# Moving the base products of two graph layers out of their projections, destination terms between two main products, and last loads begun in the gates' stage

## The chip, the cores and the metric

The kernel runs on one core of one Trainium2 chip. The metric is the device time of one execution in microseconds (us): the median of the timed runs. A change of 0.2% is 15 us here.

## The reference, cut to what matters

Two blocks, each a graph layer pair and a mixture of experts, act on `x` of 6250 rows and 256 features, with 100,000 edges sorted by destination. All is float32. The first graph part is two attention layers, each with a plain linear term ("base") beside it:

```python
h0 = gat_conv(inputs, src, dst, fc1_w, attn_l1, attn_r1, bias1, H1, D1)      # 8 heads of 32
h1 = jax.nn.relu(h0 + norm * (inputs @ wb0.T + bb0))
h2 = gat_conv(h1, src, dst, fc2_w, attn_l2, attn_r2, bias2, H2, OUT)         # 1 head of 256
cat = jnp.concatenate([inputs, h1], axis=-1)
return h2 + norm * (cat @ wb1.T + bb1)
# gat_conv, for one edge (src, dst):
feat = h @ fc_w.T ; el = (feat * attn_l).sum(-1) ; er = (feat * attn_r).sum(-1)
e = leaky_relu(el[src] + er[dst], 0.2) ; ex = exp(e - m[dst])
rst[dst] = sum(feat[src] * ex) / sum(ex)
```

A later pair of such layers (4 heads, then 1) has no base. The last expert part ends in `out = x + sum over 4 experts of gate * y_expert`, with gates computed from a fifth attention over 131,072 edges with 16 features.

## The kernel before

The 6250 rows are T = 49 tiles of 128. The engines have a queue each and meet at semaphores; each stage below is a block, at whose end all engines wait for one another. The order of work inside a block is the order in which the code is written. The stages around the change, with their names in the trace:

- `layernorm` writes H (the tile `acc`, whose first 256 columns are H).
- `project` (names a1, a2 in the first pair, b1, b2 in the later one). DVE copies rows, PE turns each tile over (L867), ACT copies it to `hT` (L900), PE multiplies it with the feature weights (L877) and, in a1 and a2 only, with base weights (L880; a bias row L882). ACT copies the results out (L911 to L917), SP stores them (L808): the rows of a table in DRAM for the attention, and `base_a` (512 columns: the base of the first layer and the first half of the base of the second) or `base_b` (256 columns). a1 takes one tile a turn, the others two. `L856` are small products at the start of each.
- `attend` (names g1 to g5; g1 and g2 in the first pair). The edges are in groups of G = 8 chunks of 128, 104 groups in g1 to g4, 136 in g5. A ring of 4 (g5: 8) groups holds gathered rows. POOL issues 8 indirect gathers for a group (L997). DVE's turn for group g: `z` from ring and destination terms (L1131 to L1135), the one-hot tile `M` (L1093), its turned form `MT` for group g+2 from a broadcast row of local numbers (L1115), then eight additions of group g-1's sums into `acc` (L1111), then in g1 the scaling of the gathered features (L1149). PE's turn: destination terms of the next group, 8 small products `g_pe<-er,g_MT` (L1055) after a load of 8 tile numbers into registers, then 8 main products `g_po<-g_ring,g_M` (L1080); the sums lie in a ring of 4 PSUM banks, so the 5th to the 8th wait for the additions of the 1st to the 4th. ACT: exponentials, scaling, and the copy `idx` for the gathers three groups ahead (L1005), which waits for all main products of the group before. SP loads the row of group g+2 (L971), as soon as `MT` of group g is made.
- g5 carries the last experts' products as a "side": a helper with its own products, copies and stores between those of the attention.
- `combine` (c1 to c4): DVE alone, 7 tiles at a time: sums over weights, bias, base times norm, then relu or residual. c2 adds two loaded bases first (L1207).
- `gate_scores`: DVE on small tiles. `mix`: for 7 units of 7 tiles, ACT issues the loads of four experts' results (`m_y`, 896 KB each, two buffers), DVE adds gate times result (L1982), SP stores.

Of the kernel before, what the change touches and what calls it, by code (L numbers as in the profile page):

```python
# [28 lines left out]
P = 128  # L29
N = 6250  # L30
D = 256
# [52 lines left out]
def loop(eng, turns, body, *steps, peel=False):  # L84
# [5 lines left out]
    end = turns - 1 if peel else turns  # L90
# [7 lines left out]
    if peel:  # L98
        body(end)
# [548 lines left out]
class Base:  # L648


    def __init__(self, weights, bias, out):
        self.weights, self.bias, self.out, self.n = weights, bias, out, out.shape[1]


# [106 lines left out]
def project(c, name, K, h, w_t, w_nat, attn_dram, heads, table, base=None):  # L761
# [5 lines left out]
    nb = base.n if base else 0  # L767
    W = 1 if nb > D else 2
# [5 lines left out]
    nout = 3 + (1 if one else 0) + (1 if base else 0)  # L774
    nf = D + 2 * heads
    with ExitStack() as ctx:
# [7 lines left out]
        if nb:  # L784
            wb, bstage = sb("wb", [P, 2, nb]), sb("bstage", [P, 2, W, nb])
            bias = sb("bias", [1, nb]) if base.bias is not None else None
        ps_t = [c.ps(f"{name}pt{i}", [P, W, D], ctx) for i in range(2)]
        ps_f = [c.ps(f"{name}pf{i}", [P, W, 512], ctx) for i in range(2)]
        ps_b = [c.ps(f"{name}pb{i}", [P, W, nb], ctx) for i in range(2)] if nb else None
        nload = 16 * (3 + (1 if nb else 0) + (1 if nb and bias is not None else 0))  # L790
        with nc.Block() as block:

            @block.sync
            def _(sp):
# [3 lines left out]
                if nb:  # L798
                    sp.dma_start(wb[:], base.weights.rearrange("(c p) n -> p c n", p=P)).then_inc(s_w, 16)
                    if bias is not None:  # L800
                        sp.dma_start(bias[:], base.bias).then_inc(s_w, 16)
                per = 32 if nb else 16

                def store(u, s, i):
                    nt = in_unit(u, W)
                    for out, staged in ((table, stage), (base.out, bstage)) if nb else ((table, stage),):
                        sp.wait_ge(s_out, (u + 1) * nout)
                        sp.dma_start(out[at(u * W * P, nt * P), :].rearrange("(t p) n -> p t n", p=P), staged[:, s, 0:nt, :]) \  # L808
                            .then_inc(s_store[s], 16)
                tiles(store, sp, U)  # L810
                for s in range(2):
                    sp.wait_ge(s_store[s], per * ((U + 1 - s) // 2))
# [37 lines left out]
            def _(pe):  # L850
# [19 lines left out]
                def tile(t, s, i):  # L870
# [3 lines left out]
                    for n in range(in_unit(t, W)):  # L874
# [3 lines left out]
                        if nb:  # L878
                            for k in range(2):
                                mm = pe.matmul(ps_b[s][:, n, :], turned[k], wb[:, k, :], start=(k == 0), stop=(k == 1 and bias is None))  # L880
                            if bias is not None:
                                mm = pe.matmul(ps_b[s][:, n, :], K.ones[0:1, :], bias[:], start=False, stop=True)  # L882
# [4 lines left out]
            def _(act):  # L887
# [7 lines left out]
                def turned(t, s, i):  # L895
                    act.wait_ge(s_hT, t + 1)
                    if not early(t):
                        act.wait_ge(s_mm, t - 1)
                    nt = in_unit(t, W)
                    act.copy(hT[:, s, 0:nt], ps_t[s][:, 0:nt]).then_inc(s_hTc, 1)  # L900

                def tile(t, s, i):
# [3 lines left out]
                    if not early(t):  # L906
                        act.wait_ge(s_store[s], i * (32 if nb else 16))
# [8 lines left out]
                    if nb:  # L916
                        ins += [act.copy(bstage[:, s, 0:nt], ps_b[s][:, 0:nt])]  # L917
# [6 lines left out]
def attend(c, name, K, edges, table, heads, F, er, acc, side=None):  # L924
# [19 lines left out]
    with ExitStack() as ctx:  # L944
# [7 lines left out]
        ps_w = ps_weights[:, 0:G * heads].rearrange("p (g h) -> p g h", g=G)  # L952
        if narrow_:
            ps_eo = [c.ps(f"{name}{x}", [P, 512], ctx) for x in ("pe", "po")]
            ps_e = 2 * [ps_eo[0][:, 0:G * 2 * heads].rearrange("p (g h) -> p g h", g=G)]
            ps_o = [ps_eo[1][:, k * 64:k * 64 + nr] for k in range(G)]
# [1160 lines left out]
```

## Time and profile before

| what | us |
|---|---|
| median of 3 runs | 7597.09 (7590.83 to 7598.55) |
| the profiled execution: its own time | 7586.69 |
| its span | 7585.0 |
| PE, DVE, POOL busy | 5640.5, 4583.9, 4316.8 |

The span is what the trace covers from first to last instruction. The busy sums of a page are averages over stages: a stage is read from a window of its own, and from the rows that say what ended an engine's idle time ("[idle before <-releaser]"). A start and a length in us stand at the front of each row of a timeline; merged rows have a count (x8). A float32 product shows as two matmul records.

### The profile page before, as it was taken

What the parts mean: (1) busy time and instruction counts of PE and PEld (TensorE: products, weight loads), DVE (VectorE), ACT (ScalarE), POOL (GpSimd) and SP (SyncE); (2) the same over time, 40 slices, a digit from 0 to 9 for tenths busy, and PEclk for the clock granted to TensorE, in tenths of its full rate; (3) what the DMA queues carried; (4) which work ended last, traced back from release to release, by engine and by line L of the source; (5) the groups of instructions that cost most, each with busy time, mean ns of one, the idle gap of its engine ahead of it and who ended that gap; (6) DMA issues with size and microseconds to landing.
All of it is one profiled execution on the core that took longest, in us unless ns stands there. A gap on an engine that the chain in (4) does not pass through costs nothing. (4 is left out here: it accounts for less than half of the span.)

```text
span 7585.0 us, 112583 instructions
## 1 busy us (share of the span) xinstructions
PE 5640.5 (74%) x24534; PEld 4332.7 (57%) x24535; DVE 4583.9 (60%) x10407; ACT 2373.9 (31%) x8027; POOL 4316.8 (57%) x4558
## 2 busy tenths in 40 slices
PE   5687887578778734991777786788777389999992
PEld 2355555466566632661655564666665377777772
DVE  3288888736666664735577777466666445555546
ACT  3244444232222211331444443422222123223220
POOL 0177777247777602003677775477776077777771
PEclk9878878687777757995777877777777589999985
DMA  3244444344444422211444443444444032222256
GB/s 138 90 135 134 135 134 134 96 135 132 132 132 132 117 69 96 72 56 52 131 133 133 133 133 94 124 132 132 132 132 110 12 78 54 57 52 57 52 56 176
DMA packets 448690, 802.93 MB, mean 106 GB/s; under 512 B 98141, under 2 KB 255570, under 8 KB 446974
## 3 DMA queue, kind: packets, MB, share of 16 engines
q0 software_dynamic: 200032, 468.97, 25.7%
q1 hardware_dynamic: 222958, 306.62, 12.8%
q10 hardware_dynamic: 25536, 25.69, 1.0%
q14 instruction: 127, 1.04, 0.0%
q8 instruction: 37, 0.61, 0.0%
HBM read 698.63 MB, written 103.53 MB: 106 GB/s over the span
## 5 line engine op out<-in xcount | busy, mean ns | idle before, releaser
L997 POOL DMA_INDIRECT g_ring<-table,g_idx x3328 | 3148.9, 946 | 1042.7 <-issue 989.5
L1080 PE MATMUL g_po<-g_ring,g_M 128*128 128x257 f32 (+3 forms) x8832 | 2735.6, 464 | 817.0 <-DVE acc L1111 388.1
L1080 PEld LDWEIGHTS g_po<-g_ring,g_M 128*128 128x128 f32 x8832 | 1854.6, 241 | 1518.3 <-DVE acc L1111 561.6
L1111 DVE TENSOR_TENSOR acc<-acc,g_po 128x257 f32 (+2 forms) x3328 | 1414.3, 425 | 632.8 <-DVE acc L1111 411.7
L997 POOL DMA_INDIRECT g_ring<-tab_s,g_idx x1088 | 1027.2, 944 | 352.4 <-issue 323.5
L1055 PEld LDWEIGHTS g_pe<-er,g_MT 128*128 128x128 f32 x6720 | 994.7, 231 | 220.7 <-issue 197.5
L1055 PE MATMUL g_pe<-er,g_MT 128*128 x6720 | 974.0, 280 | 92.4 <-issue 46.3
L1033 ACT ACTIVATE g_ring<-g_ring 128x32 f32<-128x32 f32 (+1 forms) x3328 | 772.9, 321 | 6.8
L1115 DVE TENSOR_TENSOR g_MT<-g_row,g_pc 128x1024 f32<-128x1024 bf16 x562 | 681.2, 1212 | 17.3 <-issue 7.5
L1131 DVE TENSOR_TENSOR g_z<-g_ring,g_pe 128x32 f32<-128x32 f32 (+2 forms) x552 | 102.5, 186 | 953.1 <-DMA g_ring<-table,g_idx 532.8
L1093 DVE TENSOR_TENSOR g_M<-g_pc,e1dst_cols 128x512 f32<-128x512 f32 x848 | 545.9, 686 | 7.6 <-ACT g_pc L1009 5.4
L1024 ACT ACTIVATE g_M<-g_M,g_wt 128x128 f32<-128x128 f32 x1664 | 508.7, 388 | 21.5 <-ACT g_wt L1020 4.5
L1026 ACT ACTIVATE g_pw<-g_z 128x32 f32<-128x32 f32 (+1 forms) x344 | 72.0, 209 | 1225.4 <-DVE g_z L1135 1224.7
L1005 ACT COPY g_idx<-e1src_cols 128x8 int32 (+1 forms) x428 | 84.0, 197 | 1157.5 <-PE g_po L1080 1094.7
L1924 PE MATMUL v_ph<-v_xT,v_w1s 128*128 128x384 f32 (+1 forms) x1088 | 412.7, 528 | 15.7 <-ACT v_xT L1944 15.7
L1111 DVE TENSOR_TENSOR agg<-agg,g_po 128x21 f32 x1088 | 192.7, 177 | 353.0 <-PE g_po L1080 216.7
L1933 PE MATMUL v_py<-v_w2s,v_hT 128*128 128x256 f32 x1568 | 377.5, 391 | 0.0
L1149 DVE TENSOR_TENSOR g_ring<-g_ring,g_pw 128x64 f32<-128x64 f32 (+2 forms) x688 | 369.1, 578 | 0.4 <-issue 0.2
L1662 POOL DMA_INDIRECT b_y<-slot_out,b_idx x49 | 66.9, 1366 | 517.0 <-DVE b_idx L1679 503.5
L1933 PEld LDWEIGHTS v_py<-v_w2s,v_hT 128*128 128x128 f32 x1568 | 292.3, 193 | 35.2
L1055 PEld LDWEIGHTS g_pe<-ad,g_MT 128*128 128x128 f32 x2192 | 277.2, 199 | 36.8 <-issue 17.6
L1924 PEld LDWEIGHTS v_ph<-v_xT,v_w1s 128*128 128x128 f32 x1088 | 215.2, 214 | 139.9 <-issue 28.0
(374 smaller groups left out, 4728.5 us busy)
## 6 DMA issues: line engine op xcount, KB each, us to landing
g_row<-e1locals SPq DMA_DIRECT2D x424, 256.0 KB, 3.4
g_ring<-table,g_idx POOLq DMA_INDIRECT x3328, 2.8
g_row<-e2locals SPq DMA_DIRECT2D x138, 256.0 KB
m_y<-y_dram ACTq DMA_DIRECT2D x28, 896.0 KB, 10.8
y_dram<-v_ys SPq DMA_DIRECT2D x64, 384.0 KB
g_ring<-tab_s,g_idx POOLq DMA_INDIRECT x1088, 2.4
base_a<-a_bstage SPq DMA_DIRECT2D x49, 256.0 KB, 2.0
c_ld<-base_a SPq DMA_DIRECT2D x14, 896.0 KB, 5.2
```

The lines of the kernel that those rows point to most:

```text
L997: pool.indirect_dma_start(out=ring[:, r, k, 0:width], out_offset=None, in_=table, in_offset=bass.IndirectOffsetOnAxis(ap=idx[:, r, k:k + 1 ...
L1024: act.activation(M[:, r % MB, k, :], M[:, r % MB, k, :], ACT.Copy, scale=wt[:, r % 2, k, :]).then_inc(s_sc, 1)
L1033: act.activation(f, f, ACT.Copy, scale=ring[:, r, k, F + h:F + h + 1]).then_inc(s_sa, 1)
L1055: mm = pe.matmul(ps_e[b][:, k, :], MT[:, b, k, :], er[:, at(ids[k]), 0:2 * heads].rearrange("p a h -> p (a h)"), start=True, stop=True)
L1080: pe.matmul(ps_o[k][:, 0:nr], M[:, r % MB, k, :], ring[:, r, k, 0:nr], start=True, stop=True).then_inc(s_main, 1)
L1093: v.tensor_tensor(M[:, m, 4 * half:4 * half + 4, :], numbers.unsqueeze(1).to_broadcast([P, 4, P]), cols, ALU.is_equal).then_inc(s_M, 1)
L1111: v.tensor_tensor(a, a, ps_o[k][:, 0:nr], ALU.add).then_inc(s_add, 1)
L1115: v.tensor_tensor(MT[:, b].rearrange("p k e -> p (k e)"), row[:, b].rearrange("p k e -> p (k e)"), own_number.to_broadcast([P, G * P]), AL ...
L1131: st(v.tensor_tensor(zb, ring[:, r, :, el:el + heads], ps_e[b][:, :, 0:heads], ALU.add))
L1149: v.tensor_tensor(f, f, ps_w[:, hs, :].unsqueeze(3).to_broadcast([P, mid, heads, F // heads]), ALU.mult).then_inc(s_sc, 1)
L1924: mm = pe.matmul(self.ps_h[f % 2][:, 0:w], self.w1s[:, e, k, f * P:(f + 1) * P], self.xT[:, k, 0:w], start=(k == 0), stop=(k == 1))
L1933: mm = pe.matmul(self.ps_y[t // 2][:, t % 2, :], self.hT[:, f, t * P:(t + 1) * P], self.w2s[:, e, f, :], start=(f == 0), stop=(f == NF - 1))
```

## The change

The helper class `Base` goes. `project` in the first pair makes no base product any more, takes two tiles a turn in a1 too, and stores the turned tiles (`turned_x`, `turned_h`) in DRAM, 256 KB a turn. A new side, `Beside`, makes the base products inside g1 and g2, one tile for every two groups (49 tiles): SP fetches a turned tile (g1: one of 128 KB, g2: two), PE makes 3 products of 256 columns (g1) or 5 (g2), the last of them the bias row, ACT copies, SP stores 128 KB. The base of the second layer is now one sum, so c2 loads and adds one array. In g1 to g4 PE makes the destination terms of group g+2 between the 4th and the 5th main product of group g; in g1 and g2 they have one PSUM bank and wait for `z` of group g+1. `mix` becomes `Mixing` with three buffers and no loop; its first three units' loads are issued by SP at the start of the gates' stage.

```diff
-def project(c, name, K, h, w_t, w_nat, attn_dram, heads, table, base=None):
+def project(c, name, K, h, w_t, w_nat, attn_dram, heads, table, keep=None):
...
-    W = 1 if nb > D else 2
+    W = 2
...
                 def store(u, s, i):
                     nt = in_unit(u, W)
-                    for out, staged in ((table, stage), (base.out, bstage)) if nb else ((table, stage),):
-                        sp.wait_ge(s_out, (u + 1) * nout)
-                        sp.dma_start(out[at(u * W * P, nt * P), :].rearrange("(t p) n -> p t n", p=P), staged[:, s, 0:nt, :]) \
-                            .then_inc(s_store[s], 16)
+                    if keep is not None:
+                        sp.wait_ge(s_hTc, u + 1)
+                        sp.dma_start(keep[at(u * W, nt), :, :].rearrange("t p d -> p t d"), hT[:, s, 0:nt, :]).then_inc(s_keep[s], 16)
+                    sp.wait_ge(s_out, (u + 1) * nout)
+                    sp.dma_start(table[at(u * W * P, nt * P), :].rearrange("(t p) n -> p t n", p=P), stage[:, s, 0:nt, :]) \
+                        .then_inc(s_store[s], 16)
                 tiles(store, sp, U)
...
-                        if nb:
-                            for k in range(2):
-                                mm = pe.matmul(ps_b[s][:, n, :], turned[k], wb[:, k, :], start=(k == 0), stop=(k == 1 and bias is None))
-                            if bias is not None:
-                                mm = pe.matmul(ps_b[s][:, n, :], K.ones[0:1, :], bias[:], start=False, stop=True)
...
                     act.wait_ge(s_hT, t + 1)
                     if not early(t):
                         act.wait_ge(s_mm, t - 1)
+                        if keep is not None:
+                            act.wait_ge(s_keep[s], turn_of(t, s, i) * 16)
...
-                    if nb:
-                        ins += [act.copy(bstage[:, s, 0:nt], ps_b[s][:, 0:nt])]
...
+        ps_terms = [c.ps(f"{name}pe{i}", [P, 512], ctx) for i in range(1 if side else 2)]
+        ps_e = [x[:, 0:G * 2 * heads].rearrange("p (g h) -> p g h", g=G) for x in (2 * ps_terms)[0:2]]
...
-                    if narrow_:
+                    if side:
...
                 dest_terms(0, 0)
+                if not narrow_:
+                    dest_terms(1, 1)
                 def turn(i):
                     for r in range(R):
                         g = i * R + r
-                        if side:
+                        if narrow_:
                             side.tensor(pe, i, r, 0)
-                        dest_terms(g + 1, (r + 1) % 2)
-                        if side:
+                            dest_terms(g + 1, (r + 1) % 2)
                             side.tensor(pe, i, r, 1)
                         for k in range(G):
+                            if not narrow_ and k == 4 and not (isinstance(g, int) and g + 2 > NG):
+                                dest_terms(g + 2, r % 2)
...
+                        if side and not narrow_:
+                            side.tensor(pe, i, r, 0)
+                loop(pe, TURNS, turn, peel=side.PEEL if side else 1)
...
+        free = acc[:].rearrange("p t f -> p (t f)")
+        o, q = (free[:, k * T * 16:(k + 1) * T * 16].rearrange("p (t n) -> p t n", n=16) for k in range(2))
...
                 sp.dma_start(cs[:], consts.partition_broadcast(P)).then_inc(s_ld, 16)
+                for j in range(mixing.BUFS):
+                    mixing.load(sp, j)
...
+class Beside:
...
+    PEEL = 3
...
+    def tile(self, i, r):
+        j = i * 2 + r // 2
+        return j, not (isinstance(j, int) and j >= T)
+    def fetch(self, sp, j, b):
+        for n, source in enumerate(self.turned):
+            sp.dma_start(self.hT[:, b, n].rearrange("p k m -> p (k m)"), source[at(j), :, :].rearrange("t p d -> p (t d)")).then_inc(self.s_in[b], 16)
+    def loads(self, sp):
+        for n, source in enumerate(self.weights):
+            sp.dma_start(self.w[:, n], source.rearrange("(c p) n -> p c n", p=P)).then_inc(self.s_ld, 16)
+        sp.dma_start(self.b[:], self.bias).then_inc(self.s_ld, 16)
+        for b in range(2):
+            self.fetch(sp, b, b)
+    def store(self, sp, i, r):
+        j, real = self.tile(i, r)
+        if r % 2 == 0 or not real:
+            return
+        b = r // 2
+        sp.wait_ge(self.s_out, j + 1)
+        sp.dma_start(self.out[at(j * P, P), :], self.stage[:, b]).then_inc(self.s_store[b], 16)
+        if not (isinstance(j, int) and j + 2 >= T):
+            self.fetch(sp, j + 2, b)
...
+    def tensor(self, pe, i, r, part):
+        j, real = self.tile(i, r)
+        if r % 2 or part or not real:
+            return
+        b, n = r // 2, len(self.turned)
+        if isinstance(j, int) and j == 0:
+            pe.wait_ge(self.s_ld, 16 * (len(self.weights) + 1))
+        else:
+            pe.wait_ge(self.s_out, j)
+        pe.wait_ge(self.s_in[b], (i + 1) * 16 * n)
+        for m in range(n):
+            for k in range(2):
+                pe.matmul(self.ps[:, 0:D], self.hT[:, b, m, k, :], self.w[:, m, k, :], start=(m == 0 and k == 0), stop=False)
+        pe.matmul(self.ps[:, 0:D], self.K.ones[0:1, :], self.b[:], start=False, stop=True).then_inc(self.s_mm, 1)
+    def scalar(self, act, i, r):
+        j, real = self.tile(i, r)
+        if r % 2 == 0 or not real:
+            return
+        b = r // 2
+        act.wait_ge(self.s_mm, j + 1)
+        if not (isinstance(i, int) and i == 0):
+            act.wait_ge(self.s_store[b], i * 16)
+        act.copy(self.stage[:, b], self.ps[:, 0:D]).then_inc(self.s_out, 1)
...
+class Mixing:
...
+    C, BUFS = 7, 3
+    def __init__(self, c, y_dram, ctx):
+        self.y_dram = y_dram
+        self.y = c.sb("m_y", [P, self.BUFS, EXPERTS2, self.C, D], F32, ctx)
+        self.s_y = [c.sem(f"m_y{s}") for s in range(self.BUFS)]
+    def load(self, eng, j):
+        for e in range(EXPERTS2):
+            eng.dma_start(self.y[:, j % self.BUFS, e], self.y_dram[e, j * self.C * P:(j + 1) * self.C * P, :].rearrange("(t p) d -> p t d", p=P)) \
+                .then_inc(self.s_y[j % self.BUFS], 16)
+    def run(self, c, X, gates, out):
+        nc, C, NE = c.nc, self.C, EXPERTS2
+        s_dve, s_out = c.sem("m_dve"), c.sem("m_out")
         with nc.Block() as block:
             @block.scalar
             def _(act):
-                def seven(j, s, i):
-                    if not early(j):
-                        act.wait_ge(s_dve, (j - 1) * NE * C)
-                    for e in range(NE):
-                        act.dma_start(y[:, s, e], y_dram[e, at(j * C * P, C * P), :].rearrange("(t p) d -> p t d", p=P)).then_inc(s_y[s], 16)
-                tiles(seven, act, T // C)
+                for j in range(self.BUFS, T // C):
+                    act.wait_ge(s_dve, (j - self.BUFS + 1) * NE * C)
+                    self.load(act, j)
             @block.vector
             def _(v):
-                def seven(j, s, i):
-                    v.wait_ge(s_y[s], (i + 1) * 16 * NE)
+                for j in range(T // C):
+                    v.wait_ge(self.s_y[j % self.BUFS], (j // self.BUFS + 1) * 16 * NE)
                     for e in range(NE):
                         if e:
                             v.wait_ge(s_dve, j * NE * C + e * C)
-                        for t in range(C):
-                            o = X[:, at(j * C + t), :].rearrange("p a d -> p (a d)")
-                            v.scalar_tensor_tensor(o, y[:, s, e, t, :], gates[:, at(j * C + t), e], o, ALU.mult, ALU.add).then_inc(s_dve, 1)
-                tiles(seven, v, T // C)
+                        for t in range(j * C, (j + 1) * C):
+                            v.scalar_tensor_tensor(X[:, t, :], self.y[:, j % self.BUFS, e, t % C, :], gates[:, t, e:e + 1], X[:, t, :],
+                                                   ALU.mult, ALU.add).then_inc(s_dve, 1)
...
-                table8, Base(a["w_base"], a["b_base"], base_a))
+                table8, keep=turned_x)
         make_columns(c, K, e1)
         exact_shifts(c, "x1_", K, e1, table8, 8, D, K.er)
-        attend(c, "g1_", K, e1, table8, 8, D, K.er, acc)
-        combine(c, "c1_", K, acc, 8, H, a["L0_gnn_bias1"], (base_a[:, 0:D],), relu=True, degree=True)
+        attend(c, "g1_", K, e1, table8, 8, D, K.er, acc,
+               Beside(K, "s1_", (turned_x,), (a["w_base"][:, 0:D],), a["b_base"][:, 0:D], base_a))
+        combine(c, "c1_", K, acc, 8, H, a["L0_gnn_bias1"], (base_a,), relu=True, degree=True)
         project(c, "a2_", K, H, a["L0_gnn_fc2_wT"], a["L0_gnn_fc2_w"], a["attn_a2"], 1,
-                table1, Base(a["w_base2"], None, base_b))
+                table1, keep=turned_h)
         exact_shifts(c, "x2_", K, e1, table1, 1, D, K.er)
-        attend(c, "g2_", K, e1, table1, 1, D, K.er, acc)
-        combine(c, "c2_", K, acc, 1, X, a["L0_gnn_bias2"], (base_a[:, D:2 * D], base_b), residual=True)
+        attend(c, "g2_", K, e1, table1, 1, D, K.er, acc,
+               Beside(K, "s2_", (turned_x, turned_h), (a["w_base"][:, D:2 * D], a["w_base2"]), a["b_base"][:, D:2 * D], base_b))
+        combine(c, "c2_", K, acc, 1, X, a["L0_gnn_bias2"], (base_b,), residual=True)
...
-        gate_scores(c, K, hg, ad, agg, a["gate_norm"], gates)
-        mix(c, X, gates, y_dram, out)
+        mixing = Mixing(c, y_dram, ctx)
+        gate_scores(c, K, hg, ad, agg, a["gate_norm"], gates, mixing, acc)
+        mixing.run(c, X, gates, out)
```

SP in the loop of g1, before: from the loop's head (`g1_row` is the row load, `g1_MT` counts the turned forms made).

```order
L92 UNCONDITIONAL_BRANCH
L92 ISA
L971 ISA [waits g1_MT]
L971 DMA g1_row<-e1locals 128x1024
L971 ISA [waits g1_MT]
L971 DMA g1_row<-e1locals 128x1024
```

The same place in the changed kernel (`s1_out` counts ACT's copies of the side's result; `s1_hT` is the fetched turned tile):

```order
L959 ISA [waits g1_MT]
L959 DMA g1_row<-e1locals 128x1024
L1865 ISA
L1866 ISA [waits s1_out]
L1866 DMA base_a<-s1_stage 128x256
L1850 ISA
L1850 DMA s1_hT<-turned_x 128x256
L959 ISA [waits g1_MT]
L959 DMA g1_row<-e1locals 128x1024
```

A store and a fetch now stand after every second row load, and the wait for `s1_out` stands ahead of the next two row loads.

PE in g1, before: the end of a group's main products (`g1_po3` is the 8th) and what follows.

```order
L1079 REGISTER_ALU [waits g1_sa]
L1080 MATMUL g1_po3<-g1_ring,g1_M 128x265 [waits g1_add]
L1045 ISA
L1045 TENSOR_LOAD e1ids_row
L1053 REGISTER_ALU [waits g1_z]
L1055 ISA [waits g1_MT]
L1055 MATMUL g1_pe0<-er,g1_MT 128x16
```

The changed kernel at the same place, the end of an even group's main products:

```order
L1070 MATMUL g1_po3<-g1_ring,g1_M 128x265 [waits g1_add]
L1892 REGISTER_ALU
L1893 ISA [waits s1_out]
L1896 MATMUL s1_ps<-s1_w,s1_hT 128x256 [waits s1_in0]
L1896 MATMUL s1_ps<-s1_w,s1_hT 128x256
L1897 MATMUL s1_ps<-s1_b,ones 128x256
L1062 ISA
L1069 ISA [waits g1_sc]
L1070 MATMUL g1_po0<-g1_ring,g1_M 128x265 [waits g1_add]
```

And between its 4th and 5th main product:

```order
L1062 REGISTER_ALU
L1070 MATMUL g1_po3<-g1_ring,g1_M 128x265 [waits g1_add,g1_sc]
L1032 ISA
L1032 TENSOR_LOAD e1ids_row
L1040 REGISTER_ALU [waits g1_z]
L1042 ISA [waits g1_MT]
L1042 MATMUL g1_pe0<-er,g1_MT 128x16
```

The terms (`g1_pe0`) moved from behind the 8th main product to behind the 4th, and the three side products (`s1_ps`) stand behind the 8th of each even group.

## Rows read from the trace of the kernel before

**Rows 1.** the page, section 1: busy time of each engine

```profile
PE 5640.5 (74%) x24534; PEld 4332.7 (57%) x24535; DVE 4583.9 (60%) x10407; ACT 2373.9 (31%) x8027; POOL 4316.8 (57%) x4558
```

**Rows 2.** line L997's gathers on POOL, whole trace: count, duration ns

```profile
L997 POOL DMA_INDIRECT g_ring<-table,g_idx x3328: 940/947/1191, 348.1 to 5845.7; - x196
```

**Rows 3.** windows: PE, PEld, DVE, ACT, POOL busy us, clock, DMA share, GB/s

```profile
800.00:900.00 100.00, 78.41 (x324) 57.08 (x323) 80.95 (x161) 41.06 (x190) 75.63 (x81) 0.82 0.50 134
7300.00:7400.00 100.00, 92.70 (x529) 82.46 (x527) 51.21 (x176) 27.31 (x62) 75.62 (x81) 0.83 0.79 52
```

**Rows 4.** timeline of the first projection (start, length us): PE's tile, ACT's last copy

```profile
94.89 3.58 PE L856 MATMUL a_pf<-a_fold,a_wn 128*128 128x8 f32 x16 [56.91 <-DVE a_fold L834]
...
202.38 0.44 PE L867 MATMUL a_pt<-ident,a_rows 128*128 128x128 f32 x2
...
205.39 1.12 PE L882 MATMUL a_pb<-a_bias,ones 1*128 1x512 f32 x2
...
206.44 0.44 PE L867 MATMUL a_pt<-ident,a_rows 128*128 128x128 f32 x2
...
300.04 0.62 ACT L917 COPY a_bstage<-a_pb 128x512 f32<-128x512 f32 x1
```

**Rows 5.** timeline of the second and fourth projection: PE's first, ACT's last

```profile
1484.14 3.57 PE L856 MATMUL a_pf<-a_fold,a_wn 128*128 128x1 f32 x16 [76.87 <-DVE a_fold L834]
...
1586.56 0.42 ACT L917 COPY a_bstage<-a_pb 128x256 f32<-128x256 f32 x1
...
4738.13 3.58 PE L856 MATMUL b_pf<-b_fold,b_wn 128*128 128x1 f32 x16 [37.19 <-DVE b_fold L834]
...
4799.95 0.19 ACT L915 COPY er<-b_pf 128x1 f32<-128x1 f32 x1
```

**Rows 6.** timeline of DVE over one group of the first attend

```profile
800.05 0.22 DVE L1131 TENSOR_TENSOR g_z<-g_ring,g_pe 128x64 f32<-128x64 f32 x1 [0.53 <-DMA g_ring<-table,g_idx]
...
801.91 1.21 DVE L1115 TENSOR_TENSOR g_MT<-g_row,g_pc 128x1024 f32<-128x1024 bf16 x1
...
807.89 1.81 DVE L1149 TENSOR_TENSOR g_ring<-g_ring,g_pw 128x768 f32<-128x768 f32 x2
809.89 0.22 DVE L1131 TENSOR_TENSOR g_z<-g_ring,g_pe 128x64 f32<-128x64 f32 x1 [0.20 <-DMA g_ring<-table,g_idx]
```

**Rows 7.** timeline of PE over the same group

```profile
803.52 2.65 PE L1080 MATMUL g_po<-g_ring,g_M 128*128 128x265 f32 x8 [1.08 <-DVE acc L1111]
806.79 1.95 PE L1055 MATMUL g_pe<-er,g_MT 128*128 x16 [0.63 <-issue]
808.97 3.67 PE L1080 MATMUL g_po<-g_ring,g_M 128*128 128x265 f32 x8 [0.23 <-DVE g_ring L1149]
```

**Rows 8.** landing of DMAs: row loads of the first attend; all base_b stores

```profile
DMA to landing us min/median/max: 3.2/3.4/3.8
...
base_b<-a_bstage SPq DMA_DIRECT2D x24, 256.0 KB, 2.5
```

**Rows 9.** timeline of DVE over one group of the second attend

```profile
2017.20 1.21 DVE L1115 TENSOR_TENSOR g_MT<-g_row,g_pc 128x1024 f32<-128x1024 bf16 x1
...
2025.38 0.17 DVE L1131 TENSOR_TENSOR g_z<-g_ring,g_pe 128x8 f32<-128x8 f32 x1 [2.20 <-DMA g_ring<-table,g_idx]
```

**Rows 10.** timeline of the second combine

```profile
2664.07 2.02 DVE L1207 TENSOR_TENSOR c_ld<-c_ld 128x1792 f32<-128x1792 f32 x1 [1.64 <-DMA c_ld<-base_b]
```

**Rows 11.** timeline of the gates' stage and the mix, and one stretch of it

```profile
7443.59 0.34 SPq L1815 DMA_DIRECT2D u_cs<-in_gate_norm  x1
...
7470.15 87.44 ACTq L1970 DMA_DIRECT2D m_y<-y_dram  x28
7483.28 23.01 DVE L1982 SCALAR_TENSOR_TENSOR X<-m_y,gates,X 128x256 f32<-128x256 f32 x56 [13.63 <-DMA m_y<-y_dram]
...
7566.48 11.55 DVE L1982 SCALAR_TENSOR_TENSOR X<-m_y,gates,X 128x256 f32<-128x256 f32 x28 [3.65 <-DMA m_y<-y_dram]
...
7475.00:7480.00 5.00, 0.00 (x0) 0.00 (x0) 0.00 (x0) 0.00 (x0) 0.00 (x0) 0.50 1.10 348
```

More of the change, by code:

```diff
@@ L81, in leave, with loop @@
         self.base, self.n = 0, before + turns * period
-def loop(eng, turns, body, *steps, peel=False):
+def loop(eng, turns, body, *steps, peel=0):
     before = [s.n for s in steps]
@@ L89, in loop @@
     periods = [s.n - b for s, b in zip(steps, before)]
-    end = turns - 1 if peel else turns
+    end = turns - peel
     if end > 1:
@@ L97, in loop, with turn_of @@
         s.leave(end, b, p)
-    if peel:
-        body(end)
+    for i in range(end, turns):
+        body(i)
+def turn_of(t, s, i):
+    return t // 2 if isinstance(t, int) else i + (1 - s)
 def early(t):
@@ L773, in project @@
     s_rows = sem("rows")
-    nout = 3 + (1 if one else 0) + (1 if base else 0)
+    s_keep = [sem("keep0"), sem("keep1")]
+    nout = 3 + (1 if one else 0)
     nf = D + 2 * heads
@@ L783, in project @@
         vm = sb("vm", [P, 2])
-        if nb:
-            wb, bstage = sb("wb", [P, 2, nb]), sb("bstage", [P, 2, W, nb])
-            bias = sb("bias", [1, nb]) if base.bias is not None else None
         ps_t = [c.ps(f"{name}pt{i}", [P, W, D], ctx) for i in range(2)]
         ps_f = [c.ps(f"{name}pf{i}", [P, W, 512], ctx) for i in range(2)]
-        ps_b = [c.ps(f"{name}pb{i}", [P, W, nb], ctx) for i in range(2)] if nb else None
-        nload = 16 * (3 + (1 if nb else 0) + (1 if nb and bias is not None else 0))
+        nload = 16 * 3
         with nc.Block() as block:
@@ L906, in tile @@
                     if not early(t):
-                        act.wait_ge(s_store[s], i * (32 if nb else 16))
+                        act.wait_ge(s_store[s], i * 16)
                     nt = in_unit(t, W)
@@ L982, in turn @@
                             side.store(sp, i, r)
-                loop(sp, TURNS, turn, peel=bool(side))
+                loop(sp, TURNS, turn, peel=side.PEEL if side else 0)
                 if side:
-                    side.store(sp, TURNS, 1)
                     side.stored(sp)
@@ L999, in turn @@
                                 in_offset=bass.IndirectOffsetOnAxis(ap=idx[:, r, k:k + 1], axis=0)).then_inc(s_gat[r], 16)
-                loop(pool, TURNS, turn, peel=bool(side))
+                loop(pool, TURNS, turn, peel=side.PEEL if side else 0)
             @block.scalar
@@ L1039, in turn @@
                             side.scalar(act, i, r)
-                loop(act, TURNS, turn, peel=bool(side))
+                loop(act, TURNS, turn, peel=side.PEEL if side else 0)
             @block.tensor
@@ L1081, in turn @@
                                       start=True, stop=True).then_inc(s_main, 1)
-                loop(pe, TURNS, turn, peel=bool(side))
+                        if side and not narrow_:
+                            side.tensor(pe, i, r, 0)
+                loop(pe, TURNS, turn, peel=side.PEEL if side else 1)
             @block.vector
@@ L1154, in turn @@
                             side.vector_results(v, i, r)
-                loop(v, TURNS, turn, st, peel=bool(side))
+                loop(v, TURNS, turn, st, peel=side.PEEL if side else 0)
                 ids = load_ids(NG - 1)
@@ L1873, in stored @@
     def stored(self, sp):
+        self.store(sp, self.UNITS, 1)
         sp.wait_ge(self.s_store, 16 * self.UNITS * self.NE)
@@ L1952, in scalar @@
                 act.activation(self.hT[:, f, 0:w], self.ps_h[f % 2][:, 0:w], ACT.Gelu, bias=self.b1s[:, e, f:f + 1]).then_inc(self.s_act, 1)
-def mix(c, X, gates, y_dram, out):
-    nc = c.nc
-    C, NE = 7, EXPERTS2
-    s_y, s_dve, s_out = [c.sem("m_y0"), c.sem("m_y1")], c.sem("m_dve"), c.sem("m_out")
-    with ExitStack() as ctx:
-        y = c.sb("m_y", [P, 2, NE, C, D], F32, ctx)
+class Mixing:
[11 more added lines that the diff above has]
+        s_dve, s_out = c.sem("m_dve"), c.sem("m_out")
         with nc.Block() as block:
```

60 lines of the change are left out of this document (37 added, 23 removed).

## The prediction, made before the changed kernel was run

> **What bounds the kernel now.** The page shows no engine above 74% [rows 1], but that is an average over stages, so I read windows of 100 us first. In every window inside the five attends POOL is busy 75.6 us, whatever else runs: at a DMA share of 0.50 and, in the fifth, at 0.79 [rows 3]. One gather takes 0.947 us [rows 2]; 0.947/0.756 makes 1.25 us from gather to gather, 10.0 us for a group of eight, 1040 us for the 104 groups of one attend. The reader is to see a queue that never waits for another engine. So in the attends only what slows POOL's chain counts, and nothing that PE saves there shortens them. The timeline of DVE says how near the next bound is: in g1 a turn runs from z to z in 9.84 us, the idle time before the next z is 0.20 (0.53 at the one before) and ends with a gather's landing [rows 6]. DVE's own turn is 9.64 us and so has 0.36 us to spare in 10.0. In g2 the idle time before z is 2.2 us [rows 9]. The other stages are bound by one engine each: the first projection by PE, tile after tile without a pause [rows 4]; the combines by DVE; the mix first by its loads, which DVE awaits for 13.6 us and again for 3.65 us before the last unit [rows 11].
>
> **The change, part by part.** The sum is made against the profiled execution (7586.7 us, span 7585.0), 10.4 us under the median of 7597.1; I add the difference to that median.
>
> First projection. From PE's first small product at 94.89 to the end of ACT's last copy at 300.66 it takes 205.8 us; one tile takes 206.44 - 202.38 = 4.06 [rows 4]. The fourth projection is the same code without base and with two tiles a turn: 4738.13 to 4800.14, 62.0 us [rows 5]. The gain is 143.8 us at most. Off it: eight heads instead of one make the products 272 columns wide instead of 258, about 1 us in all; and the turned tiles are now stored. A turn of the fourth projection takes about 2.2 us, and ACT may overwrite `hT` only once its store has landed. A store of 256 KB issued right behind a table store lands in 2.5 us [rows 8]. From ACT's last copy of a turn: SP's two issues 0.6, landing 2.5, the next `hT` copy 0.6, the copies out 0.8: 4.5 us for two turns, just above 2 x 2.2. With 530 KB a turn in flight I take 2.4 a turn, 5 us more over 25 turns. Gain 137.5; bounds 115 (3.1 us a turn) and 143.
>
> Second projection. 1484.14 to 1586.98 is 102.8 us, less 62.0 is 40.8 [rows 5], less 5 for the stores: 36; bounds 20 and 41.
>
> Second combine. Seven additions of 2.02 us (2.05 with the gap) go, and the wait of 1.64 us for base_b [rows 10]: 16.
>
> Gates and mix. From 7470.15 to the end are 114.9 us. At the start of the gates' stage (7443.6) 12 loads of 0.92 MB can begin; at 348 GB/s [rows 11] all 11 MB are there by about 7477, the first unit long before 7470. Later units need 4.6 MB each, 13 us, but with three buffers 24 us in hand. DVE then sets the pace: seven units of 11.55 us, some 0.1 between, and the last 7.0 us from DVE's end to the span's end as now: 88.6. Gain 26; I take 25, since SP's twelve issues may hold the end of the gates' stage a little. Bounds 12 (loads set the pace) and 27.
>
> Terms between the 4th and 5th product. In mid-attend they earn nothing, as POOL sets the pace. At the end of g1 to g4 there is one set of terms less ahead of the last main products; 1.95 us each at most 8 together [rows 7], half of it likely taken back by the terms in the group before: 3, bounds 0 and 8. What hides the moved terms: four products end about 2.7 us after z (they begin 0.9 ahead of it and take 3.67), the terms 0.25 + 1.95 later at 4.9, the last four at 0.5 each at 6.9, where they ended at 6.1 before [rows 7]. DVE adds the fifth at about 5.6, so it waits 0.1 at most. Gains: 137.5 + 36 + 16 + 25 + 3 = 217.5.
>
> The sides in g1 and g2: this is where I expect the loss. Their products lie in PE's idle time. But SP is one queue, and its order in the loop is: two row loads, wait for `s1_out`, store, fetch, two row loads. The row load behind the wait is that of group 4i+4, which DVE needs for MT in turn 4i+2, while ACT's copy that SP waits for comes only in turn 4i+1, behind all main products of group 4i. Before, the row load was issued two turns ahead. Count from z of turn 4i+1 in g1: main products end at 6.9; three products of 256 columns, each half of the 512-column product of 1.12 us [rows 4], 8.5; ACT's copy 0.42 [rows 5], 9.0; two issues of SP, 0.34 and the gap each [rows 11], 9.8; landing 3.4 [rows 8] and I add 0.4 for the store and fetch ahead: 13.6. DVE stands ready for MT at 9.64 + 1.86 = 11.5. So it stalls about 2 us in every second turn. From MT to the next z are 7.8 us [rows 6]: a pair of groups takes 21.3 us against 20.0. Of 49 pairs that is 64 us, less 2.5 recovered in the last seven groups: I take 60. The ring of four groups hides none of it, since DVE itself ends late. Bounds: with PE at full clock and 3.4 landing 20.2 a pair, 8 us; with the products at half clock and a landing of 4.5 about 24 a pair, 190 us.
>
> The same in g2: five products 2.5 and two fetches. Main products end at 6.3 (the terms await z and finish before the additions begin), side 8.8, copy 9.3, three issues 10.6, landing 3.8: 14.4. MT to z is 25.38 - 2.20 - 17.20 = 6.0 [rows 9]: 20.4 a pair, 19 us over 49 pairs. Here DVE's 2 us to spare in each of the last groups recover up to 12: I take 10; bounds 0 and 100.
>
> The Trainium skill, "DMA: Bandwidth & Descriptors", section "Queues, rings and completion order", says that each DMA engine takes the descriptors of one issuer's ring in order. By that rule the row load lies behind store and fetch; no row here shows the three together, and an estimate by this rule alone would put g1's pair nearer 22 than 21.3, some 35 us more. The sum above doesn't use it.
>
> Net: 217.5 - 70 = 147.5, so 7597 - 148 = **7449 us**.
>
> **The rivals.**
> (a) The stalls are small, under 20 us together. For it: full clock on PE puts g1 at 20.2 and g2 at 19.8 a pair, by 0.2 us only over POOL's pace. Against it: the four products of 3.67 us [rows 7] are far from the 2.3 that half of 1.12 each would make, so they run partly at 1.2 GHz (the window's granted clock is 0.82 [rows 3]), and they follow a stretch in which PE did little but the terms; the change leaves PE idle there in every second group. Time: 7597 - 217 + 10 = 7390, at best 7370.
> (b) Larger stalls, 120 to 200 us: the row load lands in 4.5 us, or the side products run at half clock, which adds 1.5 us; each 0.5 us on the chain costs 25 us in g1 and up to 25 in g2. Time 7500 to 7580, say 7540.
> (c) The other side, slower: the same wait of SP, now deciding. From 22.2 us a pair in both g1 and g2, 2.2 over POOL's 20.0, it takes 98 x 2.2 = 216 us and so all of the gain; at 23 the time is 7670. It needs the chain 1.8 us longer in g2 and 0.9 in g1 than I count; only half-clock products together with a late landing in both would make that.
> (d) The additional transfers slow the gathers themselves: POOL's 1.25 us rising by 0.05 makes 83 us over the 1664 gathers of g1 and g2. Against it: the pace is the same at DMA shares 0.50 and 0.79 [rows 3]. Time 7530; it is counted under (b).
> (e) The projections don't reach 62 us because the stores of 530 KB a turn set the pace, 3.1 us a turn: 45 us less gain, 7490. Counted in the first case.
>
> **How the numbers follow.** Main case 0.58 (7410 to 7500), (a) 0.20, (b) with (d) 0.17, (c) 0.04, no change within 15 us 0.01. What a measurement of this kernel can tell from no change is about 0.2%, 15 us. Faster by more: 0.94; the same 0.02; slower 0.04. The range from 7375 to 7535 leaves the better tail of (a) and the worse half of (b) out.
>
> **What would show it.** In the changed trace: the first projection's turns at about 2.4 us with ACT waiting for the store of `hT`; POOL at 75.6 us per window in g3 to g5 as now, but below that in g1 once the ring's lead is used up (about 71); DVE's MT (the row of `g_MT`) idle before it for about 2 us in every second turn of g1, ended by the landing of `g_row`; z in g1 no longer awaiting gathers; g1 from first to last gather some 50 us longer, g2 about 10; mix 26 us shorter with DVE unbroken. I am wrong if MT never waits for its row (then a), if SP's wait for `s1_out` ends much earlier than 9 us after z, or if the pair lasts over 22 us.

## The result: 0.3% slower, with g1 and g2 giving back more than the rest gained

Changed kernel: 7617.52 us median of 6 runs (7594.15 to 7643.4); kernel before, on the same chip: 7593.16 (7584.45 to 7598.55). The ratio is 1.0033, 95% interval 1.0021 to 1.0044: slower, by a little over what can be told from no change. The forecast was 7449, with 0.04 for slower. The profiled execution took 7594.15 (span 7592.1), the shortest of the six, against 7586.69 before; stages are compared on these two. They are 7 us apart where the medians are 24 apart, so some 17 us of the loss by medians stand in none of the differences below.

The first reading is the length of each stage, from the first instruction of one block to the first of the next (attends: from their first gather to the combine's first load).

| stage | before | after | difference | forecast |
|---|---|---|---|---|
| a1, to the edges' numbers | 251.8 | 111.4 | -140.5 | -137.5 |
| g1 | 1060.4 | 1199.9 | **+139.5** | +60 |
| a2 | 114.8 | 73.9 | -40.9 | -36 |
| g2 | 1061.2 | 1151.1 | **+89.9** | +10 |
| c2 | 127.2 | 111.2 | -16.0 | -16 |
| b1, g3 and combine | 1164.8 | 1163.6 | -1.2 | -3 for the terms in all |
| b2, g4 and combine | 1204.5 | 1200.2 | -4.2 | |
| gates and mix | 141.4 | 114.9 | -26.5 | -25 |

g5 took 5 us more (1383.1 against 1378.0); over the other runs it lies between 1376 and 1387 us with the same code, so this is spread. Outside g1 and g2 each stage came out within 5 us of its forecast.

The windows, where [rows 3] stand before (columns as there); the second is in g2:

```profile
800.00:900.00 100.00, 74.59 (x308) 56.73 (x308) 69.56 (x140) 38.25 (x174) 67.03 (x71) 0.78 0.46 127
2000.00:2100.00 100.00, 76.24 (x356) 60.09 (x354) 56.40 (x127) 29.11 (x102) 69.81 (x75) 0.83 0.49 138
7300.00:7400.00 100.00, 87.42 (x500) 74.12 (x499) 49.69 (x163) 26.94 (x59) 75.63 (x81) 0.89 0.72 51
```

POOL, 75.6 us in every window before, is down to 67.0 in g1 and 69.8 in g2, and unchanged in g5: the first two attends are no longer bound by the gathers. The waits say who stopped whom. Engine, line, what it waited for: us, times, longest; the first three in 300 to 1360, the last three in 1700 to 2600:

```profile
DVE g_MT L1107 <- DMA g_row<-e1locals: 153.6, 46, 5.0
POOL g_ring L984 <- ACT g_idx L992: 144.8, 62, 5.0
SPq L1866 <- ACT s_stage L1907: 944.5, 46, 24.7
...
DVE g_MT L1107 <- DMA g_row<-e1locals: 226.1, 41, 6.9
POOL g_ring L984 <- ACT g_idx L992: 109.1, 66, 4.2
SPq L1866 <- ACT s_stage L1907: 767.0, 40, 20.7
```

SP stands nearly all the time at its wait for the side's copy (`s_stage`); DVE waits for its row in every second turn, 3.3 us each in g1 and 5.5 in g2 (where 2.2 us of a turn had been spare, [rows 9]); and POOL waits for its indices, since all behind DVE runs late. The chain in one pair of groups of g1 (start, length), DVE's rows where [rows 6] stand before:

```profile
800.16 0.21 DVE L1123 TENSOR_TENSOR g_z<-g_ring,g_pe 128x64 f32<-128x64 f32 x1
806.83 1.70 PE L1896 MATMUL s_ps<-s_w,s_hT 128*128 128x256 f32 x4
809.18 0.37 ACT L1907 COPY s_stage<-s_ps 128x256 f32<-128x256 f32 x1 [1.82 <-PE s_ps L1897]
809.74 0.35 SPq L1866 DMA_DIRECT2D base_a<-s_stage  x1
810.29 0.33 SPq L1850 DMA_DIRECT2D s_hT<-turned_x  x1
811.18 0.87 SPq L959 DMA_DIRECT2D g_row<-e1locals  x2
815.69 1.22 DVE L1107 TENSOR_TENSOR g_MT<-g_row,g_pc 128x1024 f32<-128x1024 bf16 x1 [4.05 <-DMA g_row<-e1locals]
823.43 0.22 DVE L1123 TENSOR_TENSOR g_z<-g_ring,g_pe 128x64 f32<-128x64 f32 x1
```

Store, fetch and two row loads leave SP one behind the other; the row is there 4.5 us after its issue, and the pair lasts 23.3 us instead of 20.0. In g2 the same, with one more fetch:

```profile
2020.20 0.17 DVE L1123 TENSOR_TENSOR g_z<-g_ring,g_pe 128x8 f32<-128x8 f32 x1 [0.41 <-issue]
2028.67 0.37 ACT L1907 COPY s_stage<-s_ps 128x256 f32<-128x256 f32 x1 [2.12 <-PE s_ps L1897]
2029.23 0.35 SPq L1866 DMA_DIRECT2D base_b<-s_stage  x1
2029.78 0.34 SPq L1850 DMA_DIRECT2D s_hT<-turned_x  x1
2030.22 0.40 SPq L1850 DMA_DIRECT2D s_hT<-turned_h  x1
2030.82 0.87 SPq L959 DMA_DIRECT2D g_row<-e1locals  x2
2035.02 1.22 DVE L1107 TENSOR_TENSOR g_MT<-g_row,g_pc 128x1024 f32<-128x1024 bf16 x1 [4.86 <-DMA g_row<-e1locals]
2041.44 0.17 DVE L1123 TENSOR_TENSOR g_z<-g_ring,g_pe 128x8 f32<-128x8 f32 x1 [0.39 <-issue]
```

This pair lasts 21.2 us; the mean of 40 is 22.2.

The parts that gained, where [rows 4] and [rows 11] stand before. ACT waits about 1 us a turn of 2.3 us for the store of the turned tiles, and the mix runs unbroken:

```profile
123.20 0.59 ACT L890 COPY a_hT<-a_pt 128x512 f32<-128x512 f32 x1 [0.83 <-DMA turned_x<-a_hT]
125.64 0.59 ACT L890 COPY a_hT<-a_pt 128x512 f32<-128x512 f32 x1 [1.00 <-DMA turned_x<-a_hT]
...
7504.70 80.31 DVE L2077 SCALAR_TENSOR_TENSOR X<-m_y,gates,X 128x256 f32<-128x256 f32 x196 [0.75 <-PEq L1759]
```

### The profile page after: what moved, and what is told of

Same layout as the page of the kernel before. It is cut to its first block and busy times, and to the rows that moved or that the text cites. A ratio compares the mean times of both kernels' runs of the same rounds, so it can differ in the third digit from the quotient of the medians.

```text
span 7592.1 us, 112683 instructions
## 1 busy us (share of the span) xinstructions
PE 5498.8 (72%) x24830; PEld 4388.4 (58%) x24831; DVE 4562.4 (60%) x10376; ACT 2365.4 (31%) x7955; POOL 4317.8 (57%) x4558
## 5 line engine op out<-in xcount | busy, mean ns | idle before, releaser
L1070 PE MATMUL g_po<-g_ring,g_M 128*128 128x257 f32 (+3 forms) x8832 | 2654.8, 458 | 1026.6 <-DVE acc L1103 438.4
L1070 PEld LDWEIGHTS g_po<-g_ring,g_M 128*128 128x128 f32 x8832 | 1898.6, 243 | 1628.7 <-DVE acc L1103 611.8
L1042 PEld LDWEIGHTS g_pe<-er,g_MT 128*128 128x128 f32 x6720 | 905.4, 211 | 135.4 <-issue 102.3
L1042 PE MATMUL g_pe<-er,g_MT 128*128 x6720 | 870.1, 265 | 70.2 <-DVE g_MT L1107 46.2
```

Source lines behind the costliest of these rows:

```text
L1042: mm = pe.matmul(ps_e[b][:, k, :], MT[:, b, k, :], er[:, at(ids[k]), 0:2 * heads].rearrange("p a h -> p (a h)"), start=True, stop=True)
L1070: pe.matmul(ps_o[k][:, 0:nr], M[:, r % MB, k, :], ring[:, r, k, 0:nr], start=True, stop=True).then_inc(s_main, 1)
```

## The experiments

Theory A: what stands ahead of the row load in SP's queue (the wait, the store, the fetches) costs g1 and g2 all they lost. Rival B: the side's products, copies and transfers do, wherever they stand. The third question is what the terms' new place does by itself. All medians are beside 7585.65 us (the first four runs) or 7585.88 (the last four) for the kernel before.

**The store one row load later.** The whole edit to the changed kernel is the turn in which `Beside.store` acts:

```diff
-        j, real = self.tile(i, r)
-        if r % 2 == 0 or not real:
-            return
-        b = r // 2
+        if r % 2 or (r == 0 and isinstance(i, int) and i == 0):
+            return
+        j, b = (i * 2, 0) if r else (i * 2 - 1, 1)
+        if isinstance(j, int) and j >= T:
+            return
```

> The changed kernel with one thing moved: SP's wait for the side's result, its store and its fetch stand behind the next row load (that of group 4i+4) instead of ahead of it. The same products, copies and transfers remain. Theory A (the row load queued behind SP's wait, store and fetch makes DVE late): DVE's MT waits for no row, z goes back to the gathers' pace, g1 from first gather to the combine's first load 1060 to 1066 us (1199.9 in the changed kernel), g2 1060 to 1068 (1151), time 7617 - 135 - 85, about 7395, ratio to the kernel before 0.974. Rival B (the side's products, copies or transfers slow PE, the gathers or the additions wherever they stand): g1 stays above 1140, g2 above 1110, time above 7540.

Measured: 7359.73 us (5 runs), ratio 0.9703 (0.9690 to 0.9716). g1 1060.3 us, g2 1056.0. But for the first group of an attend, which waits in the kernel before too, no MT waits for a row in either. One window in g1 and one in g2:

```profile
800.00:900.00 100.00, 81.85 (x362) 61.02 (x360) 81.87 (x166) 43.52 (x198) 75.63 (x81) 0.88 0.54 149
2000.00:2100.00 100.00, 85.13 (x372) 66.04 (x371) 61.79 (x140) 30.13 (x105) 75.63 (x81) 0.84 0.54 152
```

POOL is back at 75.63 with all of the side's work in place and a DMA share of 0.54. A holds, B falls: the loss was an order in SP's queue. It is below the 7395 expected mostly because that was counted down from the changed kernel's median, 23 us above its profiled execution, whose stages gave the differences.

**The wait alone.** SP waits for `s1_out` ahead of the row load as in the changed kernel; store and fetch follow the two row loads.

```diff
                     for r in range(R):
+                        if side and not narrow_:
+                            side.ahead(sp, i, r)
                         load_row(i * R + r + 2, r % 2)
...
+    def ahead(self, sp, i, r):
...
+        sp.wait_ge(self.s_out, j + 1)
```

> The changed kernel with SP's wait for the side's result left ahead of the row load, but store and fetch moved behind the two row loads. It parts the price of the wait from that of the transfers. Theory A1 (wait and transfers add up: about 1.4 us of two issues in g1, 2.0 us of three in g2, and some 1.1 us because the row lands in 4.5 instead of 3.4): MT's wait falls from 3.4 to about 1 us in g1, the pair of groups from 22.8 to about 20.5 us, g1 about 1085; in g2 the pair would need under 20, so g2 about 1064; time about 7410. Rival A2 (it is the wait for the result alone, since the side products end so late): g1 above 1150, g2 above 1110, time above 7530.

Measured: 7394.74 us (4 runs), ratio 0.9746 (0.9731 to 0.9762). g1 1101.8, g2 1055.5. So with the wait alone 41 of g1's 139.5 us are left, and store and fetch ahead of the row add 98. In g2 the wait alone costs nothing, though MT still waits for its row 49 times, 169 us in all: that idle time lies under the gathers' pace. There the loss needs the transfers ahead too. A1 was right in kind and 17 us short in g1.

**ACT's queue.** The side's store and fetch are issued by ACT behind its copy, and SP has nothing of the side in its loop.

```diff
         act.copy(self.stage[:, b], self.ps[:, 0:D]).then_inc(self.s_out, 1)
+        act.wait_ge(self.s_out, j + 1)
+        act.dma_start(self.out[at(j * P, P), :], self.stage[:, b]).then_inc(self.s_store[b], 16)
+        if not (isinstance(j, int) and j + 2 >= T):
+            self.fetch(act, j + 2, b)
```

> The changed kernel with the side's store and fetch issued by ACT behind its own copy, and nothing of the side left in SP's loop. Theory A: no MT waits, g1 and g2 at 1060 to 1070 us, time 7390 to 7405; ACT's two or three issues of about 0.4 us each lie in its idle time. Rival B (the transfers, not their place in SP's queue): g1 above 1140, g2 above 1110. If ACT's issues matter, the scaling of the next group starts late and g1 is 1075 to 1100.

Measured: 7351.85 us (4 runs), ratio 0.9695 (0.9680 to 0.9710); g1 1061.2, g2 1056.0. A second way of taking the side out of the row loads' way gives the same; ACT's issues cost nothing. It is 38 us under the lower end of what was expected, in the main for the same reason as the first.

**The late row alone.** As the wait alone, but the second row load, the store and the fetch go only when MT of the first row is made.

```diff
-                        sp.wait_ge(s_MT, g - 1)
+                        sp.wait_ge(s_MT, g if side and not narrow_ and b else g - 1)
```

> As the kernel with the wait left ahead of the row load and the transfers behind it, but the second row load, the store and the fetch go out only once MT of the first row is made, so the late row is alone in SP's queue. In that kernel's g1 the row took 3.99 us from its issue to MT, against a landing of 3.4 in the kernel before. Theory N (what is issued right behind the row, the second row above all, shares the DMA engines with it): 3.4 to 3.5 from issue to MT, the pair of groups 20.3 instead of 20.8 us, g1 about 1075 instead of 1102, time about 7370. Rival (a row that starts so late meets the gathers of the ring and lands in 4.0 whatever stands behind it): g1 at 1100, 7395.

Measured: 7413.46 us (4 runs), ratio 0.9764 (0.9749 to 0.9779). On the landing N held, on the time it missed: g1 is 1128.3, 26 us longer than with the wait alone (the profiled execution is the slowest of the four, 7436.88; by the medians the whole kernel is 19 us longer). Landing of the row loads in g1, of the kernel before, the changed one, the wait alone and this one, in 400 to 1360 or 300 to 1260:

```profile
DMA to landing us min/median/max: 3.2/3.4/3.8
```

```profile
DMA to landing us min/median/max: 3.6/4.6/5.3
```

```profile
DMA to landing us min/median/max: 3.5/4.2/5.1
```

```profile
DMA to landing us min/median/max: 3.4/3.7/4.5
```

From issue of the late row to MT, meaned over 44 or 45 pairs: 4.54 us changed, 3.99 with store and fetch moved from in front of it to behind, 3.54 with nothing right behind it at all. So here neighbours in the queue cost the row load about 0.5 us in front and 0.5 behind. Why g1 was longer all the same: from z to the start of ACT's copy, which SP awaits, the mean is 9.49 us instead of 8.50 with the wait alone, more than the landing gives back, and the pair takes 21.3 us instead of 20.8. The turn that doesn't wait for its row took over 11 us in 11 of 48 cases, against 3 of 45. In the one at 530 us the terms between 4th and 5th product took 3.44 us at a granted clock of 0.50 instead of 1.85 at 1.00, and DVE waited for the 5th. That is the half clock of the next paragraphs. Over 400 to 1300 us the two kernels' clocks are nearly the same, 0.80 and 0.81; why more of the half-clock stretches meet the terms in this order stays open.

**The terms alone.** The kernel before, with only the destination terms moved between the 4th and 5th main product (in g1 to g4).

```diff
                         for k in range(G):
+                            if not narrow_ and k == 4 and not (isinstance(g, int) and g + 2 > NG):
+                                dest_terms(g + 2, r % 2)
```

> The kernel before with one part of the change alone: in g1 to g4 PE makes the destination terms of group g+2 between the 4th and 5th main product. No side in g1 or g2, projections, bases and mix as before. Theory A (the terms' place costs nothing while POOL sets the pace): 0 to 8 us faster than before, 7588 to 7596, g1 and g2 at 1060 us. Rival C (terms in the middle of the main products delay the additions, and so z): g1 and g2 longer by 10 us or more, slower than before.

Measured: 7613.16 us (4 runs), ratio 1.0042 (1.0027 to 1.0057), slower. g2, g3 and g4 are shorter by 4.4, 2.8 and 4.4 us; g1 is 24.3 us longer, 1084.8. Rival C was right, in g1. The window and two turns of it:

```profile
800.00:900.00 100.00, 81.33 (x315) 65.52 (x313) 77.05 (x155) 40.86 (x190) 73.74 (x79) 0.69 0.47 132
```

```profile
800.88 3.43 PE L1054 MATMUL g_pe<-er,g_MT 128*128 x16
...
804.15 3.88 PE L1082 MATMUL g_po<-g_ring,g_M 128*128 128x265 f32 x8
805.53 0.43 DVE L1115 TENSOR_TENSOR acc<-acc,g_po 128x265 f32 x1 [1.18 <-PE g_po L1082]
...
813.29 1.86 PE L1054 MATMUL g_pe<-er,g_MT 128*128 x16
814.99 2.04 PE L1082 MATMUL g_po<-g_ring,g_M 128*128 128x265 f32 x8
815.83 0.43 DVE L1115 TENSOR_TENSOR acc<-acc,g_po 128x265 f32 x1 [0.24 <-PE g_po L1082]
```

The granted clock is 0.69 where [rows 3] had 0.82. In 30 of the 86 turns in 300 to 1250 us the terms take over 2.6 us. In the 3.43 us shown the granted clock is 0.50, that is 1.2 GHz, and the last four products stand behind them, so DVE's 5th to 8th additions wait for them, 1.18 us and three times 0.45: 11.6 us a turn instead of the 10.0 of the gathers. In the next turn the same sixteen products take 1.86, at a granted clock of 1.00, 2.4 GHz.

**Products that nothing uses.** If it is the clock, more work should make g1 shorter. The terms-only kernel with, in g1, three products of 256 columns into a bank that nobody reads, behind every second group (and one bank for the terms and the wait for z, to make room); and its control without these products.

```diff
+                        if fill is not None and r % 2 == 0:
+                            for _ in range(3):
+                                pe.matmul(ps_fill[:, 0:256], K.ones[:], fill, start=True, stop=True)
```

> The kernel before with the terms moved (g1 24 us longer than before, granted clock 0.71, terms of 3.43 us in the slow turns) and, in g1 alone, three products of 256 columns that nothing uses, behind the main products of every second group, at the place of the side's. One PSUM bank for the terms and the wait for z in g1, as the changed kernel has. Theory K (without the side's products TensorE's clock falls in the middle of the main products; more work there brings it back): granted clock 0.80 or more, g1 back to about 1060 us, time about 7586 on this chip's scale. Rival M (the new place costs PE time as such; more products make it worse): g1 1085 or more.

> The control for the kernel with unused products: the same, one bank for the terms and the wait for z in g1, but without those products. Theory K: g1 about 1085 us and a clock of 0.71, as with two banks. Rival: if g1 is 1060 here, it was the second bank or the missing wait that cost the time, and the clock theory falls.

Measured: 7576.64 us (10 runs), ratio 0.9983 (0.9974 to 0.9992), and for the control 7612.84 (7 runs), 1.0036 (1.0024 to 1.0047). g1 is 1064.9 and 1093.7. Windows, with the unused products and without:

```profile
800.00:900.00 100.00, 82.33 (x354) 64.11 (x353) 80.26 (x161) 41.06 (x190) 75.61 (x81) 0.84 0.49 134
```

```profile
800.00:900.00 100.00, 80.57 (x315) 65.05 (x314) 77.05 (x154) 39.86 (x185) 73.88 (x79) 0.70 0.49 133
```

Adding 156 products takes 36 us off the median, and g1 is 29 us shorter: theory K. The control is 9 us longer in g1 than the kernel with two banks, so the one bank is not what helps. g1 with the products is still 4.5 us longer than before the terms moved. The mean of one record of the main products over 400 to 1400 of each shows it too (busy us, mean ns, idle before):

```profile
L1084 PE MATMUL g_po<-g_ring,g_M 128*128 128x265 f32 x1594 | 545.5, 488 | 172.7 <-DVE g_ring L1156 152.0 <-DVE acc L1118 20.1
```

```profile
L1084 PE MATMUL g_po<-g_ring,g_M 128*128 128x265 f32 x1546 | 594.6, 549 | 194.2 <-DVE g_ring L1153 194.2
```

The Trainium skill, "TensorE: Matmul & The Clock Gate", section "What's actually happening", says that the clock is set by how busy TensorE has lately been; these two kernels agree, at 0.84 and 0.70. But the busy sum of a window is no measure of it: the kernel before had 0.82 at 78.4 us of busy PE in 100 [rows 3], and the same products in the new order 0.69 at 81.3, since a product at half clock counts as longer. That the new place of the terms lowers the clock is shown; why it does is not.

**The terms back.** Then, does the change need the new place at all? The best order of the store, with the terms behind the 8th product as before.

```diff
-                            if not narrow_ and k == 4 and not (isinstance(g, int) and g + 2 > NG):
-                                dest_terms(g + 2, r % 2)
```

> The kernel with the store one row load later (7360), with the destination terms back in their old place behind the 8th main product, in g1 to g4. Theory T (the sides need the new place: between two groups' main products PE has 2.5 us in the kernel before, the terms take 1.95 of them, three side products 1.5 more, so main products start about 1 us late in every second group and DVE has 0.36 a group to spare): g1 10 to 20 us longer than 1060, time 7370 to 7385. Rival K (the clock theory alone: the old place kept the clock at 0.81 and the sides add activity): the same or up to 5 us faster, 7350 to 7362.

Measured: 7379.62 us (5 runs), ratio 0.9719 (0.9705 to 0.9732); g1 1079.9, 20 more than with the terms between, g2 1060.5. T holds. The row that decides, with the products before it:

```profile
809.73 0.69 PE L1895 MATMUL s_ps<-s_b,ones 1*128 1x256 f32 x2
810.36 1.96 PE L1042 MATMUL g_pe<-er,g_MT 128*128 x16
812.17 3.22 PE L1067 MATMUL g_po<-g_ring,g_M 128*128 128x265 f32 x8
812.42 0.22 DVE L1120 TENSOR_TENSOR g_z<-g_ring,g_pe 128x64 f32<-128x64 f32 x1 [1.35 <-PE g_pe L1042]
```

Side products and terms together don't fit between two groups' main products: z waits for its terms.

## Why the prediction was wrong

- **First projection, second projection, c2, gates and mix:** right, 223.9 us gained against 214.5 forecast. The bound of 2.4 us a turn by the store of `hT` was there (2.3, ACT waiting for that store).
- **Place of the loss:** right. SP's wait for `s1_out` ahead of the row load, DVE's MT late in every second turn, POOL below its pace for want of indices.
- **The step that failed is the size of a pair of groups**, forecast at 21.3 us in g1 (its terms make 21.4) and 20.4 in g2; meaned over 45 and 40 pairs they took 22.8 and 22.2, which is over the 22 that the prediction had named as a sign of being wrong. Its terms, forecast and measured from z, g1 then g2:

| term | g1 | g2 |
|---|---|---|
| z to the start of ACT's copy | 8.5, was 8.80 | 8.8, was 8.91 |
| copy to the row's issue | 1.3, was 1.75 | 1.8, was 2.37 |
| issue to MT | 3.8, was 4.54 | 3.8, was 4.46 |
| MT to z | 7.8, was 7.72 | 6.0, was 6.42 |

The largest miss is the landing: the 3.4 of [rows 8] is that of a row load alone in the queue, and I added 0.4 for store and fetch but nothing for the second row load issued right behind. Next are SP's issues: I counted their 0.34 and a small gap, while they follow at 0.4 to 0.9 from start to start here, and in g2 three starts lie between copy and row. In g2 MT to z had been read from one turn of the kernel before. Against POOL's 20.0 a pair, 1.3 and 0.4 us had been forecast and 2.8 and 2.2 came; 49 pairs make 137 and 106, against 139.5 and 89.9 measured; g2 recovers some in its last groups, whose turns take 8.0 us, as forecast. Three terms in g1 were 0.3 to 0.7 us short, 1.5 together, and that doubled the loss, because only what stands above the gathers' pace is paid. In g2 four terms were 0.1 to 0.7 short, 1.8 together, where 0.4 above the pace had been forecast, and that is nearly the whole price.
- **The rule on a queue's order:** by the Trainium skill, "DMA: Bandwidth & Descriptors", section "Queues, rings and completion order", each DMA engine takes an issuer's descriptors in the order of its ring. The sum did not use it. The runs agree that what stands ahead delays the row (4.54 us to MT with store and fetch ahead, 3.99 without), and show besides a delay by what stands behind it (3.99 and 3.54).
- **Rival (c)** named the right point, 22.2 us a pair in both; I gave it 0.04 on the ground that it took half-clock products and a late landing together. That ground was false. Measured it took neither in full: the copy came 0.3 us later than counted in g1 and 0.1 in g2, the landing 0.7 later in both, and SP's issues made up the rest in g1, with MT to z in g2.
- **Terms:** "In mid-attend they earn nothing" was wrong in g1 for that part alone: +24.3, by a clock that fell to 0.69; "DVE waits 0.1 at most" reads one turn at [rows 7]'s durations. In the changed kernel the side's products hold the clock up, and this cost doesn't show (g1 1060.3 once the row load is free). The tails gained 4 us each in g2 and g4, and 1 to 3 in g3, more than the 3 in all.
- **The gain was real:** with the store one row load later the kernel is at 7360, 226 us less than before; the stages above sum to 224 without g1 to g4.

## What to carry to other kernels

A wait put into a queue prices everything behind it: list what that queue issues next, who needs it and how long before, and put the wait behind the load whose user comes first. When a chain lies near the bound's own pace, write its sum with every issue and with a landing measured among as many neighbours as it will have, for a few tenths of a microsecond a turn can decide between nothing and a hundred. And a part that is free beside another may cost alone: try each both ways.

## What the runs showed of the hardware

- TensorE's granted clock depends on what else is in the turn: 0.82 in a window of g1 in the kernel before, 0.69 with the terms between the main products, 0.70 with one bank, and 0.84 with 156 unused products added to that, which makes the kernel 36 us shorter.
- A 256 KB row load (128 partitions of 2 KB) that lands in 3.4 us alone took 4.5 from issue to use right behind a store and a fetch of 128 KB and ahead of a second row, at a DMA share of 0.46, under the 0.50 of before.
- SP's issues follow one another at 0.4 to 0.9 us from start to start, though the rows give each 0.33 to 0.40.
